# Two-layer graph network on one core: layer 0's weighted sums with the weights standing, and layer 1's compare with its node column in PSUM

## What was changed

In layer 0, `he` grows from 129 to 194 columns: behind the time and the 128 columns of h stand the 32 features, the 32 times and a one, which ScalarE copies there from a smaller buffer `rest` (`widen`). The sums were 16 matmuls with the rows as weights and `prob` moving (80 columns); they are now 8 with `prob` as weights and 193 columns moving, into `p_sumT` (80 nodes by 193). ScalarE copies that to SBUF (`copy_sums`) and TensorE turns it back in two transposes (`turn_back`), a step later; `fades` and `add` move one step later too. `rest` has three buffers where it had seven, `turns` is computed in place, and `qT` shares memory with `heT1`.

In layer 1, the compare that makes `hotT` is a `scalar_tensor_tensor` where it was a `tensor_scalar`; its node column is an operand broadcast from PSUM, where it was a per-partition scalar in SBUF.

```diff
@@ layer 0, buffers
-            he = [sb(f"he{k}", [P, J, ROW], ctx=ctx) for k in range(SLOTS)]
-            rest = [sb(f"rest{k}", [P, J // 2, A2, 2], ctx=ctx) for k in range(SLOTS)]
+            he = [sb(f"he{k}", [P, J, WIDE], ctx=ctx) for k in range(SLOTS)]
+            rests = [sb(f"rest{k}", [P, J // 2, 2 * FE, 2], ctx=ctx) for k in range(3)]
+            fades_k = [sb(f"fade{k}", [P, W], ctx=ctx) for k in range(3)]
+            sumT = sb("sumT", [W, D + A2], ctx=ctx)
+            p_sums = ctx.enter_context(nc.psum_tensor("p_sum", [P, 2 * W + D + A2], F32))
+            p_sumT, p_sum = p_sums[0:W, 2 * W:2 * W + D + A2], p_sums[:, 0:2 * W].rearrange("p (k w) -> p k w", k=2)
...
@@ layer 0, TensorE
                             e.wait_ge(prob_done, val(e, n + 1))
+                            e.wait_ge(wide_done, val(e, n + 1))
+                            again(e, sumT_done, val(e, n))
+                            for j in range(J):
+                                mm = e.matmul(p_sumT, prob[:, j, :], he[u][:, j, 1:WIDE], start=(j == 0), stop=(j == J - 1))
+                            mm.then_inc(sum_full, 1)
+
+                        def turn_back(c):
+                            n = count(c)
+                            e.wait_ge(sumT_done, val(e, n + 1))
                             again(e, added, val(e, n))
-                            for j in range(J):
-                                e.matmul(p_sum[:, 0, :], he[u][:, j, 1:ROW], prob[:, j, :], start=(j == 0), stop=(j == J - 1))
-                            for j in range(J):
-                                mm = e.matmul(p_sum[0:A2, 1, :], rest[u][:, j // 2, :, j % 2], prob[:, j, :], start=(j == 0), stop=(j == J - 1))
-                            mm.then_inc(sum_full, 1)
+                            e.transpose(p_sum[:, 0, :], sumT[:, 0:D], ident[0:W, 0:W])
+                            e.transpose(p_sum[0:A2, 1, :], sumT[:, D:D + A2], ident[0:W, 0:W]).then_inc(back_full, 1)
...
                                 scores(shift(c, 1))
-                                if not is_last(shift(c, 1)):
-                                    turn(shift(c, 2))
-                            if not is_first(c) and not is_first(shift(c, -1)):
+                            if behind(c, 3):
+                                turn_back(shift(c, -3))
+                            if not is_last(c) and not is_last(shift(c, 1)):
+                                turn(shift(c, 2))
+                            if behind(c, 2):
                                 sums(shift(c, -2))
@@ layer 0, ScalarE
+                        def widen(c):
+                            e.wait_ge(feat_done, val(e, count(c) + 1))
+                            e.wait_ge(he_done, val(e, count(c) + 1))
+                            e.sem_inc(passed, 1)
+                            e.activation(he[c[1]][:, :, ROW:ROW + 2 * FE].rearrange("p (k q) f -> p k f q", q=2), rest_of(c)[:, :, :, :], ACT.Copy).then_inc(wide_done, 1)
+
+                        def copy_sums(c):
+                            n = count(c)
+                            e.wait_ge(sum_full, val(e, n + 1))
+                            e.sem_inc(passed, 1)
+                            again(e, back_full, val(e, n))
+                            e.sem_inc(passed, 1)
+                            e.activation(sumT[:, :], p_sumT, ACT.Copy).then_inc(sumT_done, 1)
...
                                 copy_turns(shift(c, 1))
-                                if not is_last(shift(c, 1)):
-                                    times(shift(c, 2))
+                            if behind(c, 3):
+                                copy_sums(shift(c, -3))
+                            if not is_last(c) and not is_last(shift(c, 1)):
+                                times(shift(c, 2))
                             if not is_first(c):
                                 exps(shift(c, -1))
+                            if not is_last(c) and not is_last(shift(c, 1)):
+                                widen(shift(c, 2))
@@ layer 0, VectorE
                             e.wait_ge(faded, n1)
-                            e.wait_ge(sum_full, n1)
-                            e.tensor_tensor(here, here, p_sum[:, :, :], ALU.add).then_inc(added, 1)
+                            e.wait_ge(back_full, n1)
+                            if not is_last(c):
+                                e.wait_ge(sumT_done, val(e, count(c) + 2))
+                            e.tensor_tensor(here, here, p_sum, ALU.add).then_inc(added, 1)
...
+                            if behind(c, 4):
+                                add(shift(c, -4), starts[4])
+                            if behind(c, 3):
+                                fades(shift(c, -3), starts[3])
                             if not is_first(c):
-                                if not is_first(shift(c, -1)):
-                                    if not is_first(shift(c, -2)):
-                                        add(shift(c, -3), starts[3])
-                                    fades(shift(c, -2), starts[2])
                                 belows(shift(c, -1), starts[1])
@@ layer 1
-            p_iota = ctx.enter_context(nc.psum_tensor("p_iota", [P, W], F32))
+            p_nodes = ctx.enter_context(nc.psum_tensor("p_iota", [P, W + 1], F32))
+            p_iota, p_node = p_nodes[:, 0:W], p_nodes[0:W, W:W + 1]
...
-                            e.tensor_scalar(hotT[:, :, :], dst_row[u][:, :].rearrange(row_j, j=J), start_b[0:W, bass.ds(number(c), 1)], node_c[:, 0:1],
-                                            ALU.subtract, ALU.is_equal).then_inc(hotT_done, 1)
+                            e.scalar_tensor_tensor(out=hotT[:, :, :], in0=dst_row[u][:, :].rearrange(row_j, j=J), scalar=start_b[0:W, bass.ds(number(c), 1)],
+                                                   in1=p_node.unsqueeze(2).broadcast_to([W, J, P]), op0=ALU.subtract, op1=ALU.is_equal).then_inc(hotT_done, 1)
```

More of the change, by code:

```diff
@@ L27 @@
 A2 = 2 * FE + 1
+WIDE = ROW + A2
 NEVER = -1.0e30
@@ L505, in gnn_kernel @@
             dist = sb("dist", [P, J], ctx=ctx)
-            turns_w = sb("turns_w", [P, J // 2, FE, 2], ctx=ctx)
             turns = sb("turns", [P, J // 2, FE, 2], ctx=ctx)
@@ L517, in gnn_kernel @@
             rise = sb("rise", [P, W], ctx=ctx)
-            fade = sb("fade", [P, W], ctx=ctx)
+            fades_k = [sb(f"fade{k}", [P, W], ctx=ctx) for k in range(3)]
+            sumT = sb("sumT", [W, D + A2], ctx=ctx)
             prob_0 = sb("prob", [P, J * W], ctx=ctx)
-            qT = [sb(f"qT{k}", [P, G], ctx=ctx) for k in range(2)]
+            qT = [heT1[:, k * G:(k + 1) * G] for k in range(2)]
             qk_flat = [sb(f"qk{k}", [P, 2 * G], ctx=ctx) for k in range(2)]
@@ L529, in gnn_kernel @@
             p_score = [ctx.enter_context(nc.psum_tensor(f"p_score{k}", [P, J // 2, W], F32)) for k in range(2)]
-            p_sum = ctx.enter_context(nc.psum_tensor("p_sum", [P, 2, W], F32))
+            p_sums = ctx.enter_context(nc.psum_tensor("p_sum", [P, 2 * W + D + A2], F32))
+            p_sumT, p_sum = p_sums[0:W, 2 * W:2 * W + D + A2], p_sums[:, 0:2 * W].rearrange("p (k w) -> p k w", k=2)
             p_small = ctx.enter_context(nc.psum_tensor("p_small", [P, P + 2 * W], F32))
@@ L552, in gnn_kernel @@
             phase_done = sem("phase_done")
+            feat_done = sem("feat_done")
             he_done = sem("he_done")
@@ L572, in gnn_kernel @@
             faded = sem("faded")
+            wide_done = sem("wide_done")
             sum_full = sem("sum_full")
+            sumT_done = sem("sumT_done")
+            back_full = sem("back_full")
             added = sem("added")
@@ L587, in _ @@
                     for k in range(SLOTS):
-                        e.memset(rest[k][:, :, A2 - 1:A2, :], 1.0).then_inc(ready, 1)
+                        e.memset(he[k][:, :, WIDE - 1:WIDE], 1.0).then_inc(ready, 1)
                     for k in range(2):
@@ L594, in _ @@
                 def _(e):
-                    e.memset(p_sum[:, :, :], 0.0).then_inc(ready, 1)
+                    e.memset(p_sum, 0.0).then_inc(ready, 1)
                     for k in range(SLOTS):
@@ L619, in score_of, with rest_of, fade_of, behind @@
                         return scores_k[third(c)]
+                    def rest_of(c):
+                        return rests[third(c)]
+                    def fade_of(c):
+                        return fades_k[third(c)]
+                    def behind(c, k):
+                        return not (isinstance(c[0], int) and number(c) < k)
                     @block.sync
@@ L722, in turn @@
                             for k in range(J // 2):
-                                mm = e.transpose(p_turn[2][:, k * P:(k + 1) * P], rest[u][:, k, 0:2 * FE, :].rearrange("p f q -> p (f q)"), ident[:, :])
+                                mm = e.transpose(p_turn[2][:, k * P:(k + 1) * P], rest_of(c)[:, k, :, :].rearrange("p f q -> p (f q)"), ident[:, :])
                             mm.then_inc(turn_full[2], 1)
```

(58 more changed lines are left out.)

## The program it belongs to

```python
def layer0(x, last_update, edge_index, t, msg, ...):
    src, dst = edge_index
    rel_t = abs(last_update[src] - t)
    edge_attr = concatenate([msg, cos(rel_t[:, None] * time_w + time_b)], -1)   # 32 features, 32 times
    h = x @ Wx.T + bx
    q, k, v, e = h @ Wq.T + bq, h @ Wk.T + bk, h @ Wv.T + bv, edge_attr @ We.T
    alpha = sum(q[dst] * (k[src] + e), -1) / sqrt(128)
    alpha = exp(alpha - segment_max(alpha, dst)[dst])
    alpha = alpha / (segment_sum(alpha, dst)[dst] + 1e-16)
    m = segment_sum((v[src] + e) * alpha[:, None], dst)
    ...
    return tanh(h + tanh(h @ A.T + m + b_ac))

def layer1(x, edge_index, ...):
    src, dst = edge_index
    edge_new = relu(concatenate([x[src], x[dst]], -1) @ We1 + be1) @ We2 + be2
    agg = segment_sum(edge_new, dst)
    ...

x = layernorm(x + layer0(x, node_vec, ...))
x = layernorm(x + layer1(x, ...))
```

## The kernel as it stood

| | before |
|---|---|
| median of three runs | 4303.31 us |
| the profiled execution's time | 4292.47 us |
| its span | 4290.6 us |
| TensorE matmul, busy | 3482.1 us (81%) |
| GpSimd, busy | 3140.0 us (73%) |
| VectorE, busy | 2426.7 us (57%) |
| ScalarE, busy | 1483.0 us (35%) |
| chain that ended last | GpSimd 36%, issue 12%, all else near 0% |
| layer 0's chunks, 600 to 1100 us: TensorE busy, granted clock | 422.98 of 500 us, 0.92 |
| layer 1's chunks, 2300 to 2800 us: TensorE busy, granted clock | 408.75 of 500 us, 0.58 |
| GpSimd's gathers in either stretch | 400 and 376 |

### Its profile

The page is one execution under the profiler, slowest core; times in us unless marked ns, Lnnn a source line. Parts: engine busy times, 40 slices in busy tenths (PEclk is TensorE's granted clock), DMA queues, the critical chain, the costliest instruction groups (busy, mean ns, idle before and its releaser), DMA issues. The chain is left out here.

```text
span 4290.6 us, 78479 instructions
## 1 busy us (share of the span) xinstructions
PE 3482.1 (81%) x21933; PEld 2993.3 (70%) x21934; DVE 2426.7 (57%) x5831; ACT 1483.0 (35%) x2325; POOL 3140.0 (73%) x3202
## 2 busy tenths in 40 slices
PE   6888888888888888888668888888877877788786
PEld 3888888888888888888456666666666566666665
DVE  3777777777777777777554444444444444444444
ACT  3666556555655665566420101000001111111111
POOL 5677777777777777776267777777777777777775
PEclk9999999998999999999875655555566766657666
DMA  6333333333333333333343333333333333333332
GB/s 171 73 75 76 76 74 76 76 76 74 76 76 76 75 76 76 74 76 66 92 106 85 84 84 84 85 86 86 84 84 85 90 87 90 87 88 92 88 89 60
DMA packets 419865, 357.78 MB, mean 83 GB/s; under 512 B 269652, under 2 KB 347884, under 8 KB 419725
## 3 DMA queue, kind: packets, MB, share of 16 engines
q0 software_dynamic: 100032, 205.87, 21.6%
q1 hardware_dynamic: 308544, 143.31, 13.4%
q10 hardware_dynamic: 11214, 7.77, 0.7%
HBM read 335.56 MB, written 21.04 MB: 83 GB/s over the span
## 5 line engine op out<-in xcount | busy, mean ns | idle before, releaser
L1582 POOL DMA_INDIRECT msg<-p_table,src x1563 | 1600.0, 1024 | 483.6 <-issue 476.0
L706 POOL DMA_INDIRECT he<-h_table,src_i x1563 | 1477.2, 945 | 490.4 <-issue 474.6
L1599 PEld LDWEIGHTS p_edge<-r_win,hotT 80*128 80x128 f32 x3136 | 566.3, 279 | 593.6 <-issue 511.5
L1599 PE MATMUL p_edge<-r_win,hotT 80*128 80x128 f32 x3136 | 615.1, 376 | 408.0 <-DVE msg L1699 394.7
L1648 ACT ACTIVATE msg<-msg 128x1024 f32<-128x1024 f32 x196 | 207.1, 1057 | 1773.1 <-DVE msg L1699 1773.1
L1699 DVE TENSOR_TENSOR msg<-msg,p_edge 128x512 f32<-128x512 f32 x392 | 251.9, 684 | 982.9 <-DMA msg<-p_table,src 982.9
L1611 PEld LDWEIGHTS p_sum<-hot,msg 128*128 128x128 f32 x3136 | 629.6, 306 | 14.8 <-issue 12.8
L1611 PE MATMUL p_sum<-hot,msg 128*128 128x80 f32 x3136 | 638.1, 391 | 1.4 <-ACT msg L1648 1.4
L747 PE MATMUL p_score<-qk_win,heT 128*128 128x80 f32 x3136 | 445.9, 265 | 0.0
L747 PEld LDWEIGHTS p_score<-qk_win,heT 128*128 128x128 f32 x3136 | 433.5, 192 | 0.0
L1613 PE MATMUL p_count<-hot,ones 128*1 128x320 f32 x784 | 397.6, 653 | 0.0
(11 more groups left out here) (193 smaller groups left out, 4700.0 us busy)
## 6 DMA issues: line engine op xcount, KB each, us to landing
dst_row<-in_dst_dram SPq DMA_DIRECT2D x196, 320.0 KB
feat<-in_edge_attr_dram SPq DMA_DIRECT2D x196, 128.0 KB
he<-h_table,src_i POOLq DMA_INDIRECT x1563
msg<-p_table,src POOLq DMA_INDIRECT x1563
qk_win<-qk_table SPq DMA_DIRECT2D x196, 40.0 KB
qk_two<-qk_table SPq DMA_DIRECT2D x392, 20.0 KB
r_win<-r_table SPq DMA_DIRECT2D x196, 40.0 KB
qk_table<-qk SPq DMA_DIRECT2D x13, 512.0 KB, 3.2
```

The costliest lines, as they stand in the source:

```text
L706: e.indirect_dma_start(out=he[u][:, j, 0:ROW], out_offset=None, in_=h_table[:, :], in_offset=bass.IndirectOffsetOnAxis(ap=src_i[u][:, j:j ...
L1582: e.indirect_dma_start(out=msg[u][:, j, :], out_offset=None, in_=p_table[:, :], in_offset=bass.IndirectOffsetOnAxis(ap=src_i[u][:, j:j + 1 ...
L1599: mm = e.matmul(p_edge[h][:, j % 4, :], hotT[:, j, :], r_win[u][:, :], start=True, stop=True)
```

## Measured

The kernel now needs 2.9% less time.

The changed kernel takes 4177.32 us (median of eight runs, 4173.1 to 4188.79), the kernel before 4303.28 us (median of eight, 4298.46 to 4317.4). The ratio is 0.9706, with a 95% interval of 0.9691 to 0.972: 126 us less. The profiled execution took 4178.85 us, its span is 4174.7 us.

A forecast was written before the change was run, and what follows sets the result against it. GpSimd's gathers were taken to bound both layers. From 4303 us, 123 us came off for layer 1's shorter gathers and 2 us were added for layer 0's longer drain: 4182 us, range 4155 to 4225.

The forecast's parts named there:

- the gathers set the pace in both layers: GpSimd, both layers: eight gathers a chunk, about 10.1 us in layer 0 and 10.6 in layer 1, set the pace.
- The size of the gain: Layer 1's gathers: mean falls from 1024 ns to layer 0's 945, over 1563 gathers, 123 us less.
- an operand in PSUM frees the gathers: Layer 1's compare: a scalar_tensor_tensor with a PSUM operand does not hold gathers; one starting 0.07 us into it takes 0.94 us.
- TensorE could follow: Layer 1: TensorE idles 2.0 us a chunk for rows VectorE has from the gathers, against 0.63 us wanted.
- layer 0's part would cost nothing: Layer 0: fewer TensorE matmuls and two more ScalarE copies are off the path; nothing counted except 2 us for the drain.
- The 2 us counted for a longer drain: End of layer 0: the longer drain adds 2 us to the time.
- the 186 us that the copies would have cost on the path: Layer 0's ScalarE copies, about 0.95 us a chunk, wholly on the path: 4368 us; slower by over 0.2% given 0.04.

## Looking back

### Why the prediction was right

**The cause.** 125.1 of the 126 us come from layer 1's gathers on GpSimd, which fell from 1600.0 to 1474.9 us of busy time. The old compare held one gather in a chunk: 195 of the 1563 took 1.24 to 1.86 us where the others took 0.94, about 0.64 us a chunk, and they were those under the compare. The new one holds none (the greatest is 1.03 us). With the new compare alone the kernel took 4170.66 us; with the new sums of layer 0 alone it took 4311.93 us, beside 4308.2 us for the kernel before.

**That the gathers set the pace in both layers**, and TensorE does not, held. Nearly all of GpSimd's idle time between gathers is still issue (475.1 of 492.7 us in layer 0, 475.1 of 483.7 in layer 1), and layer 1's gathers, from first start to last, take 125.0 us less.

**The size of the gain** was taken as the difference between the two layers' mean gathers, (1024 - 945) ns x 1563 = 123 us. Layer 1's mean is now 944 ns. The forecast was 4182 us and the time 4177.32. That was sound: the long gathers are the whole of the difference between the two means, and all of them went.

**That an operand in PSUM frees the gathers** rested on one pair of lines from layer 0, where a gather that started 0.07 us into a scalar_tensor_tensor with an operand in PSUM took 0.94 us. It held, but with luck, for that pair could not have shown a hold: with the new form and both tensors in SBUF a gather that started 0.07 us into the compare took 0.94 us as well, and the next one was held. With the old form and its column in PSUM one that started 0.08 us in ended 0.12 us after the compare; under the 0.88 us of that pair, such a hold too would have looked like 0.88 - 0.07 + 0.12 = 0.93 us. Nor did the pair tell form from place. The trace of the kernel before has better rows. There 50 gathers start 0.1 to 0.3 us into one of layer 0's maskings, the instructions of that pair, and none takes over 0.95 us. But 22 of layer 0's gathers take over 0.97 us, and apart from the very first one all of them start under an instruction with two tensors in SBUF and end 0.81 to 0.83 us after it; for 18 it is this tensor_tensor:

```profile
1086.12 0.33 DVE L989 TENSOR_TENSOR acc<-acc,fade 128x160 f32 x1
1086.17 1.10 POOL L706 DMA_INDIRECT he<-h_table,src_i  x1 [0.30 <-issue]
```

The runs tell form from place. With the new form and both tensors in SBUF the mean gather is 1107 ns and the kernel takes 4449.37 us; with the old form and its column in PSUM the gathers are at 1030 ns and it takes 4314.42 us. It takes both, the scalar_tensor_tensor and a second tensor outside SBUF. The page "SBUF — State Buffer" of the Trainium skill, section "Who interferes with whom", states that VectorE shares a pair of SBUF ports with GpSimd: a tensor_scalar can run in a two-port mode, which takes the pair for the whole instruction, and a VectorE instruction with two SBUF inputs contends with a GpSimd instruction that reads SBUF. The traces agree: gathers of 2.40 us under the form with two SBUF tensors and 1.79 us under the tensor_scalar, against 0.94. That this tensor_scalar ran in a two-port mode no run here shows. The same section infers that a tensor_tensor would not stall the making of descriptors; the gather of 1.10 us under a tensor_tensor differs from that, and the measurement decides.

**That TensorE could follow** held: its idle time before `p_edge` that ended with the add on VectorE went from 394.7 to 339.7 us. It was forecast to give up 0.63 us a chunk and gave up 0.28. Most of the rest is its own work, which got shorter: the matmuls of the sums went from 638.1 to 585.0 us, 0.27 us a chunk.

**That layer 0's part would cost nothing** held within what was measured: with it alone the kernel took 1.0009 times as long as the kernel before, interval 0.9997 to 1.002. The 2 us counted for a longer drain cannot be told from the differences between runs: from the start of layer 0's last gather to that of layer 1's first it is 164.6 us before and 167.4 after, but 169.2 with the new compare alone, where layer 0 is as before. The two copies on ScalarE were put at 0.95 us a chunk together, after a copy of 512 contiguous elements at 585 ns. By the rows of the changed kernel between 600 and 1600 us they take 1.42 us:

```profile
L861 ACT ACTIVATE he<-rest 128x512 f32<-128x512 f32 x100 | 109.9, 1099 | 0.0
...
L869 ACT ACTIVATE sumT<-p_sum 80x193 f32<-80x193 f32 x100 | 32.2, 322 | 10.6 <-PE p_sum L791 10.6
```

The copy into `he` is 1099 ns, nearly twice what the row had promised; ScalarE had room, so the miss cost no time, and the 186 us that the copies would have cost on the path did not come. Whether layer 0's part costs some microseconds is open: the kernel without it has the lower ratio, 0.9674 against 0.9706, but its interval reaches 0.969 and the other's begins at 0.9691, and in both traces layer 0's last gather starts at 2026.2 us. Twelve runs do not settle 7 us where the runs of one kernel spread over 16.

### What to carry to other kernels

Where GpSimd starts gathers back to back, look at the greatest duration of a gather beside the median, and at which VectorE instruction runs under the long ones: here one of a chunk's eight was long, the one under the compare, and its 0.64 us a chunk were the time to be won. Look at many such pairs, since a gather that starts early under the instruction may not show the hold. A VectorE instruction that is slower but leaves the gathers alone can be the better one: here a scalar_tensor_tensor with its second tensor in PSUM took 0.85 us more a chunk on VectorE than the tensor_scalar, and gave 0.64 us a chunk back on the path. Matmuls made cheaper on an engine that waits for gathers give nothing.

### What the runs showed of the hardware that was not expected

- The same compare of 80 x 1024 elements took 1222 ns as a tensor_scalar and 2070 ns as a scalar_tensor_tensor, and 2080 ns as that with its column in SBUF. The place of the second operand costs VectorE itself next to nothing here; the form does.
- TensorE's work in layer 1 got shorter although nothing of it was changed: the matmuls of the sums went from a mean of 391 to 367 ns, though those of `p_edge` went from 376 to 381. The mean granted clock rose from 0.58 to 0.61 and from 0.60 to 0.62 in the two stretches shown, between its levels of 1.2 and 2.4 GHz, while the gathers came closer together and TensorE's waits for them got shorter.
